# A transformer block on eight cores: the first gate and up step in full-precision products on weights as they landed

## The diff under test

The first step no longer uses split operands. Its weights are multiplied in f32 as the transfer left them (`gu_raw`), and its tokens come as plain f32 copies in a new buffer `xT`, written by ScalarE from the turned tiles. The fp32r parts of the tokens are still made, for all later steps, after the three copies. The first pair is no longer split at all. The second pair comes in two transfers of 256 KB and is split in two halves. The second step now uses the general `gate_up`, with waits for each half, and its up product goes to `gu_bank[1]`. Slot 0 of `gu_raw` is loaded again only after the first step's products. The constant products grow from 7 to 8 at the start, from 2 to 3 while the inverse deviation is awaited, from 3 to 4 while the second tile is, and two more of 256 columns follow the last turn.

```diff
-WARM_START, WARM_STATS, WARM_SCALE, WARM_NORM, WARM_TURN = 7, 2, 2, 1, 3
+WARM_START, WARM_STATS, WARM_SCALE, WARM_NORM, WARM_TURN, WARM_ROUND = 8, 2, 3, 1, 4, 2
+        xT = sb("xT", [P, K, T], F32)
@@ sync: weights
                     if i == GU_RAW_SLOTS:
-                        sp.wait_ge(first_gu_lo, 2)
+                        sp.wait_ge(gu_done, 1)
-            sp.dma_start(gu_raw[:, 0, 0:H], first[0, :, :]).then_inc(first_gu_loaded, 16)
-            sp.dma_start(gu_raw[:, 0, H:GUW], first[1, :, :]).then_inc(gu_loaded[0], 16)
-            for i in range(1, PAIRS):
+            for i in range(2):
+                sp.dma_start(gu_raw[:, i, 0:H], first[2 * i, :, :]).then_inc(half_loaded[i], 16)
+                sp.dma_start(gu_raw[:, i, H:GUW], first[2 * i + 1, :, :]).then_inc(gu_loaded[i], 16)
+            for i in range(2, PAIRS):
@@ scalar
+            def copy_turned(p):
+                i, k, ks, bank = FIRST[p]
+                act.wait_ge(turned[0], p + 1)
+                act.activation(xT[:, k:k + ks, token_tile(i)],
+                               bank[:, 0:ks * P].rearrange("p (k n) -> p k n", k=ks), ACT.Copy) \
+                    .then_inc(xT_ready[p], 1)
-            first_gu_hi(0)
-            split_turned(0, 0)
-            split_turned(0, 1)
-            first_gu_hi(1)
-            split_turned(0, 2)
-            split_gu(1)
+            for p in range(len(FIRST)):
+                copy_turned(p)
+            for p in range(len(FIRST)):
+                split_turned(0, p)
+            for half in range(2):
+                half_gu_hi(1, half)
             first_silu()
@@ tensor
                 turn(0, 2)
+                warm_up(WARM_ROUND, WARM_COLUMNS // 2)
+            def first_term(i, ks):
                 for k in ks:
                     mm = pe.matmul(first_bank[i][:, 0:2 * P], xT[:, k, token_tile(i)],
-                                   gu_w[:, 0, part, 2 * k * P:2 * (k + 1) * P],
-                                   start=(first and k == ks[0]), stop=(last and k == ks[-1]))
+                                   gu_raw[:, 0, 2 * k * P:2 * (k + 1) * P], start=(k == 0), stop=(k == K - 1))
             def first_gate_up():
                 near, far = range(K // 2), range(K // 2, K)
-                first_term(0, near, 0, xT_hi, first=True)
...
-                pe.wait_ge(xT_lo_ready[0], 3)
-                first_term(1, near, 0, xT_lo)
-                first_term(1, far, 0, xT_lo, last=True).then_inc(gu_done, 1)
+                pe.wait_ge(xT_ready[0], 1)
+                pe.wait_ge(half_loaded[0], 16)
+                first_term(0, near)
+                pe.wait_ge(xT_ready[2], 1)
+                first_term(1, near)
+                pe.wait_ge(xT_ready[1], 1)
+                pe.wait_ge(gu_loaded[0], 16)
+                first_term(0, far).then_inc(first_tile_done, 1)
+                first_term(1, far).then_inc(gu_done, 1)
+                for p in range(len(FIRST)):
+                    pe.wait_ge(xT_hi_ready[0][p], 1)
+                pe.wait_ge(xT_lo_ready[0], len(FIRST))
             first_gate_up()
-            second_gate_up()
+            gate_up(1)
@@ vector
-            first_gu_split(0)
-            split_turned(0, 0)
-            split_turned(0, 1)
-            first_gu_split(1)
-            split_turned(0, 2)
-            split_gu(1)
+            for p in range(len(FIRST)):
+                split_turned(0, p)
+            for half in range(2):
+                half_gu_split(1, half)
             first_gated()
```

More of the change, by code:

```diff
@@ L54, in block_kernel @@
     POWERS = RAW_W - DISCOUNT + 1
-    PAIRS = pairs.shape[0] + 2
+    PAIRS = pairs.shape[0] + first.shape[0] // 2 + 1
     STEPS = thirds.shape[0]
@@ L132, in block_kernel @@
         bias_loaded = sem("bias_loaded")
-        first_gu_loaded = sem("first_gu_loaded")
+        half_loaded = [sem(f"half_loaded{i}") for i in range(2)]
         gu_loaded = [sem(f"gu_loaded{i}") for i in range(GU_RAW_SLOTS)]
@@ L147, in block_kernel @@
                        for n, turns in enumerate((FIRST, SECOND))]
+        xT_ready = [sem(f"xT_ready{p}") for p in range(len(FIRST))]
         xT_lo_ready = [sem(f"xT_lo_ready{n}") for n in range(2)]
@@ L151, in block_kernel @@
         gu_hi = sem("gu_hi")
-        first_gu_lo = sem("first_gu_lo")
         gu_lo = sem("gu_lo")
@@ L182, in block_kernel, with gu_hi_count, gu_lo_count @@
         stored = sem("stored")
-        def gu_hi_count(s):
-            return s + 2
+        def gu_hi_count(s, half=1):
+            return half + 1 if s < 2 else s + 1
+        def gu_lo_count(s, half=1):
+            return half + 1 if s < 2 else s + 1
         first_bank = [gu_bank[0], sum_bank[1]]
-        def up_bank(s):
-            return (turn_bank[1], 0) if s == 1 else (gu_bank[s % GU_BANKS], T)
         def power_count(m):
@@ L222, in load_gu @@
                     if i == GU_RAW_SLOTS:
-                        sp.wait_ge(first_gu_lo, 2)
+                        sp.wait_ge(gu_done, 1)
                     else:
-                        sp.wait_ge(gu_lo, i - GU_RAW_SLOTS)
+                        sp.wait_ge(gu_lo, gu_lo_count(i - GU_RAW_SLOTS))
                     if i - GU_RAW_SLOTS == BRANCH_STEP:
@@ L231, in load_gu @@
                 else:
-                    sp.dma_start(gu_raw[:, slot, 0:GUW], pairs[i - 1 - (i > BRANCH_STEP), :, :]) \
+                    sp.dma_start(gu_raw[:, slot, 0:GUW], pairs[i - 2 - (i > BRANCH_STEP), :, :]) \
                         .then_inc(gu_loaded[slot], 16)
@@ L305, in split_turned, with half_gu_hi @@
                     .then_inc(xT_hi_ready[n][p], 1)
-            def first_gu_hi(half):
-                act.wait_ge(gu_loaded[0] if half else first_gu_loaded, 16)
+            def copy_turned(p):
[4 more added lines that the diff above has]
+                    .then_inc(xT_ready[p], 1)
+            def half_gu_hi(i, half):
+                act.wait_ge((half_loaded, gu_loaded)[half][i], 16)
                 cols = slice(half * H, (half + 1) * H)
-                act.activation(gu_w[:, 0, 0, cols], gu_raw[:, 0, cols], ACT.Copy).then_inc(gu_hi, 1)
+                act.activation(gu_w[:, i, 0, cols], gu_raw[:, i, cols], ACT.Copy).then_inc(gu_hi, 1)
             def split_gu(i):
@@ L430, in half_term @@
             def half_term(s, half, part, xT, first, last):
-                bank, at = up_bank(s) if half else (gu_bank[s % GU_BANKS], 0)
                 for k in range(K):
                     col = half * H + k * P
-                    mm = pe.matmul(bank[:, at:at + T], gu_w[:, s % GU_SLOTS, part, col:col + P], xT[:, k, :],
+                    mm = pe.matmul(gu_bank[s % GU_BANKS][:, half * T:(half + 1) * T], gu_w[:, s % GU_SLOTS, part, col:col + P], xT[:, k, :],
                                    start=(first and k == 0), stop=(last and k == K - 1))
@@ L449, in first_turns @@
                 turn(0, 2)
-            def first_term(i, ks, part, xT, first=False, last=False):
+                warm_up(WARM_ROUND, WARM_COLUMNS // 2)
+            def first_term(i, ks):
                 for k in ks:
                     mm = pe.matmul(first_bank[i][:, 0:2 * P], xT[:, k, token_tile(i)],
-                                   gu_w[:, 0, part, 2 * k * P:2 * (k + 1) * P],
-                                   start=(first and k == ks[0]), stop=(last and k == ks[-1]))
+                                   gu_raw[:, 0, 2 * k * P:2 * (k + 1) * P], start=(k == 0), stop=(k == K - 1))
                 return mm
@@ L460, in first_gate_up @@
                 near, far = range(K // 2), range(K // 2, K)
-                pe.wait_ge(xT_hi_ready[0][0], 1)
-                pe.wait_ge(gu_hi, 1)
-                first_term(0, near, 0, xT_hi, first=True)
[L464 to L479, removed]
-                pe.wait_ge(xT_lo_ready[0], 3)
-                first_term(1, near, 0, xT_lo)
-                first_term(1, far, 0, xT_lo, last=True).then_inc(gu_done, 1)
+                pe.wait_ge(xT_ready[0], 1)
[10 more added lines that the diff above has]
+                pe.wait_ge(xT_lo_ready[0], len(FIRST))
             def turn_first_h():
@@ L489, in turn_first_h @@
                 mm.then_inc(first_h_turned, 1)
[L491 to L501, removed]
             def gate_up(s):
-                pe.wait_ge(gu_hi, gu_hi_count(s))
                 if s >= GU_BANKS:
@@ L513, in gate_up @@
                 for half in range(2):
+                    if half == 0 or s == 1:
+                        pe.wait_ge(gu_hi, gu_hi_count(s, half))
                     half_term(s, half, 0, xT_hi, True, False)
                     half_term(s, half, 0, xT_lo, False, False)
-                    if half == 0:
-                        pe.wait_ge(gu_lo, s)
+                    if half == 0 or s == 1:
+                        pe.wait_ge(gu_lo, gu_lo_count(s, half))
                     mm = half_term(s, half, 1, xT_hi, False, True)
@@ L537, in fuse @@
                     else:
-                        pe.wait_ge(gu_lo, STEPS + (m - 1) // 2)
```

(17 more changed lines are left out.)

## The computation

```python
xn = layernorm(x)                                   # x: 4 x 512 x 512, f32
approx_up = xn @ up_w.T                             # 128 columns
delta = xn @ gate_w.T - local_point
acc = approx_up @ local_approx_output.T
for m in 1..6:                                      # six powers
    d = exp(log|delta| * m - discount[m]) * (sign(delta) if m is odd)
    acc += (d * approx_up * (|delta| <= 2.5 if m > 4)) @ fuse_weight[:, :, m].T
ffn = silu(xn @ ffn_gate_w.T) * (xn @ ffn_up_w.T) @ ffn_down_w.T      # 1248 wide
x = x + acc + ffn
x = x + layernorm(x) @ ((qweight - zeros) * scales).T + bias
```

## Where the time went without the edit

| | before |
|---|---|
| time, median of 2 runs | 75.0 us (74.86 to 75.12) |
| the profiled execution's own time | 75.19 us |
| its span on the slowest core (all cores) | 73.4 us (72.0 to 73.4) |
| granted TensorE clock, all cores | 1.00 |
| PE busy | 69.0 us, 94% of the span |
| DVE busy | 55.0 us, 75% |
| ACT busy | 36.2 us, 49% |
| DMA, HBM read | 12.59 MB |

### Profiler output for the unedited kernel

One profiled execution on the slowest core, in us unless ns is written; L12 is line 12 of the kernel. 1 busy time (PEld: TensorE's weight loads), 2 busy tenths in 40 slices (PEclk: granted clock), 3 DMA queues, 4 the chain that ended last, 5 costly groups with the idle time before them and its releaser, 6 DMA issues.

```text
span 73.4 us, 1193 instructions; the slowest of 8 cores (72.0 to 73.4 us)
## 1 busy us (share of the span) xinstructions
PE 69.0 (94%) x435; PEld 58.7 (80%) x435; DVE 55.0 (75%) x98; ACT 36.2 (49%) x66; POOL 10.1 (14%) x22
## 2 busy tenths in 40 slices
PE   4997899999999999999999999999999999999950
PEld 1311689999898999898999989899888888888940
DVE  0048594977776999999989778499799997377730
ACT  6200658746719797977759194754702800304000
POOL 4014101980000000000000000000000001903700
PEclk9999999999999999999999999999999999999999
DMA  0997997999999999999999981000000000000052
GB/s 0 234 156 124 381 294 219 345 292 368 335 292 328 364 324 304 320 366 319 354 345 288 268 199 67 0 0 0 0 0 9 0 0 0 0 0 0 0 214 71
DMA packets 5045, 13.18 MB, mean 180 GB/s; under 512 B 560, under 2 KB 816, under 8 KB 4912
## 3 DMA queue, kind: packets, MB, share of 16 engines
q1 hardware_dynamic: 5040, 13.11, 58.4%
HBM read 12.59 MB, written 0.52 MB: 179 GB/s over the span
## 4 chain that ended last, share of the span: by engine, by line
PE 85%; DMA 6%; DVE 3%; POOL 1%; issue 1%; SPq 1%
PE gu_bank L435 37%; PE sum_bank L412 32%; PE gu_bank L555 8%; DMA X<-x 6%; PE gu_bank L454 3%; PE sum_bank L454 2%; PE turn_bank L435 2%; PE turn_bank L419 2%; DVE bn L597 1%; POOL rstd L279 1%; DVE xhat L712 1%; DVE out_sb L756 1%; SPq L250 1%; POOL var_eps L276 0%; PE gu_bank L419 0%
## 5 line engine op out<-in xcount | busy, mean ns | idle before, releaser
L435 PE MATMUL gu_bank<-xT_hi,gu_w 128*128 128x256 f32 x152 | 22.5, 280 | 0.0
L435 PEld LDWEIGHTS gu_bank<-xT_hi,gu_w 128*128 128x128 f32 x152 | 20.2, 188 | 0.7 <-ACT gu_w L321 0.2
L412 PE MATMUL sum_bank<-down_w,hT 128*128 128x512 f32 x60 | 15.4, 392 | 0.0
L622 DVE TENSOR_TENSOR gu_w<-gu_raw,gu_w 128x1024 fp32r<-128x1024 f32 x10 | 12.2, 1221 | 2.4 <-ACT gu_w L321 2.4
L412 PEld LDWEIGHTS sum_bank<-down_w,hT 128*128 128x128 f32 x60 | 10.7, 188 | 1.9
L435 PE MATMUL gu_bank<-xT_lo,gu_w 128*128 128x256 f32 x76 | 11.9, 279 | 0.0
L321 ACT ACTIVATE gu_w<-gu_raw 128x1024 fp32r<-128x1024 f32 x10 | 10.5, 1050 | 1.0 <-DMA gu_raw<-pairs 1.0
L435 PEld LDWEIGHTS gu_bank<-xT_lo,gu_w 128*128 128x128 f32 x76 | 10.2, 188 | 0.0
L412 PE MATMUL sum_bank<-fuse_w,rT 128*128 128x512 f32 x42 | 10.1, 392 | 0.0
L412 PEld LDWEIGHTS sum_bank<-fuse_w,rT 128*128 128x128 f32 x42 | 7.8, 188 | 1.6
L276 POOL TENSOR_TENSOR var_eps<-mean_var,eps 128x1 f32<-128x1 f32 x4 | 0.8, 208 | 53.1 <-DVE mean_var L599 53.1
(11 more groups left out here) (75 smaller groups left out, 82.5 us busy)
## 6 DMA issues: line engine op xcount, KB each, us to landing
gu_raw<-pairs SPq DMA_DIRECT2D x12, 512.0 KB, 12.2
third_raw<-thirds SPq DMA_DIRECT2D x11, 256.0 KB, 11.9
q_val<-q_w SPq DMA_DIRECT2D x1, 1024.0 KB, 11.5
gu_raw<-branch SPq DMA_DIRECT2D x1, 515.5 KB, 9.4
X<-x SPq DMA_DIRECT2D x2, 256.0 KB, 3.9
gu_raw<-first SPq DMA_DIRECT2D x2, 256.0 KB, 6.6
q_zero<-q_zeros SPq DMA_DIRECT2D x1, 256.0 KB, 12.1
q_scale<-q_scales SPq DMA_DIRECT2D x1, 256.0 KB, 13.7
```

The lines of the kernel that those rows point to most:

```text
L412: mm = pe.matmul(ps, a, b, start=(first and j == 0), stop=(last and j == len(pairs) - 1))
L435: mm = pe.matmul(bank[:, at:at + T], gu_w[:, s % GU_SLOTS, part, col:col + P], xT[:, k, :], start=(first and k == 0), stop=(last and k == ...
L622: dve.tensor_tensor(lo, gu_raw[:, i % GU_RAW_SLOTS, 0:GUW], hi.bitcast(F32), ALU.subtract) \
```

## Expected

TensorE was taken to bound the kernel from the last turn on. The second step would start at 9.0 + 0.2 + 3.4 to 3.75 = 12.6 to 12.95, against 12.37, 0.2 to 0.6 us later: 75.4 us, range 74.7 to 76.0.

## Measured

New time over old: 1.108, so slower.

The changed kernel takes 83.12 us (median, 82.7 to 83.5 in 13 runs), the kernel before beside it 75.09 us: 1.108 times the time, 95% interval 1.104 to 1.111. It is slower by 8 us, where 75.4 us was forecast. The profiled execution took 83.0 us, with a span of 81.2 us on its slowest core.

The account below looks back on a forecast made before the run.

Parts of the forecast that it names:

- TensorE bounds the kernel, and the second step's start moves the end by as much: From the last turn at 8.34 us on, TensorE's waits have no gap; moving the second step's start, 12.37, moves the end equally.
- Eight full-precision products take 3.4 to 3.75 us: First step: these replace 24 split products and their waits, 3.37 us; 0.47 us each gives 3.75 us for eight.
- Two constant products behind the last turn cost 0.2 to 0.3 us: Ahead of the first step: two added products of 256 columns, priced by three that took 0.49 us.
- The second step starts 0.2 to 0.6 us later: Start of the second step on TensorE: 12.6 to 12.95 us, against 12.37 before.
- The weights and copies hold nothing up: Opening: ScalarE has the token copies ready; second-step weights are split by about 12.3 us, second half by 13.0, before wanted.
- The way to a slower time was weight loads that don't hide, 1.6 us in all and 77.1 us: First step: unhidden loads add 0.2 us or more on each of eight products; chance of slower by over 2%: 0.05.

## Review

### Why the prediction was wrong

The main cause of the 8 us is the granted clock of TensorE: it falls from 1.00 to 0.81 at about 12 us, early in the second step, and stays there to the end. The clock was down on 48 of 56 pairs of neighbouring cores in 14 runs of the changed kernel. From the second step to the last product the slowest core needs 66.4 us instead of 58.4; a step of 24 products takes 3.20 us instead of 2.81. Two cores of the same execution kept the clock, and they took 72.3 and 73.7 us, not 80 to 81. Which part of the change brings the clock down is not shown.

What the prediction said, step by step:

- **TensorE bounds the kernel, and the second step's start moves the end by as much.** The first half was right, and it is why the clock hurts so much: nothing else fills the chain. The second half is the step that failed. It took the durations of all later steps as fixed, and they were not. The trace of before showed the clock at 1.00 on all cores, and the prediction gave no term and no rival to its loss.
- **Eight full-precision products take 3.4 to 3.75 us.** They took 3.46 us, 0.43 each. The estimate from the kernel's own splitting (four part products in place of three) gave 0.47 each, 3.75 us, which is 8% too long; the lower end of 3.4 was set without a working.
- **Two constant products behind the last turn cost 0.2 to 0.3 us.** They took 0.22 us.
- **The second step starts 0.2 to 0.6 us later.** Counted from the last turn it started 0.3 us later (4.33 us against 4.03). The two cores of the changed kernel that kept their clock had spans of 72.3 and 73.7 us, within a third of a microsecond of the 72.0 to 73.4 of before. By these spans the forecast of 75.4 us would have been close without the fall; that is an estimate.
- **The weights and copies hold nothing up.** Right for the slowest core, whose products follow without a wait. One other core did wait 1.2 us for its first weights, and kept its clock (its lines stand further down).
- **The way to a slower time was weight loads that don't hide, 1.6 us in all and 77.1 us.** They hide: eight products in 3.46 us, less than even the estimate with hidden loads. (75.4 + 1.6 is 77.0.) The slower time came from elsewhere.

What brings the clock down, as far as the runs go:

- Not the added constant products. The change without them took 83.1 us with 19 of 20 pairs fallen; on the same chip the kernel before with them took 75.0 us with 2 of 40.
- Not the full-precision format as such. With the first step in fp32r, 32 products in 3.83 us in place of 3.46 us of full precision, the kernel took 83.4 us and 16 of 20 pairs fell, on a chip where 8 of 28 fell with the kernel before.
- What these slow kernels share, among other parts, is a first step that runs without a break into the second. On the slowest core of before, 24 products took 3.37 us, of which 0.56 us were waits (estimated from 0.117 us a product). With a pause of 1.2 us in the middle of the full-precision products 12 of 24 pairs fell, against 16 of 16 without it on the same chip.
- A first step without a break isn't enough on a single core, and the clock falls without one too. With the added constant products alone, three cores ran the 24 split products of the first step in 2.83 to 2.85 us, with no wait, and kept their clock; the neighbour of each had waits. And the kernel before, with its waits, lost the clock on 11 of 52 and 8 of 28 pairs on two chips. The fallen cores had mean clocks of 0.84 to 0.85 there, against 0.84 with the change, from which I estimate that most fell at 13 to 14 us, at about the same place (a mean of 0.843 over 80 us, 1.00 ahead of the fall and 0.81 behind it). By these means the change makes a fall that the kernel before already had far more frequent.
- The trace of the change has a break by accident. This is core 2, which waited for its first weights, and then core 3, its neighbour, which did not (timeline of TensorE: start us, us, work, and in brackets the idle time before it and what ended it):

```profile
7.64 0.38 PE L438 MATMUL gu_bank<-warm 128*128 128x256 bf16 x2
9.20 1.10 PE L465 MATMUL gu_bank<-gu_raw,xT 128*128 128x256 f32 x4 [1.17 <-DMA gu_raw<-first]
```

```profile
7.59 0.38 PE L438 MATMUL gu_bank<-warm 128*128 128x256 bf16 x2
7.80 1.03 PE L465 MATMUL gu_bank<-gu_raw,xT 128*128 128x256 f32 x4
```

Both kept 1.00 to the end, though core 3 streamed as densely as the cores that fell. So a core's own work doesn't decide it alone: the pair falls or keeps its clock together, and here one of the two was out of step with the other by 1.4 us. Together with the three cores above it fits a reading in which the fall is likeliest when both cores of a pair run the opening without a break. These are observations in two executions and not an experiment.

The Trainium skill, page "TensorE: Matmul & The Clock Gate", section "Seeing it yourself", describes a limiter of peak current that takes the clock to 13/16 of 2.4 GHz, 0.81. The trace agrees with the level, 0.81. It says that the whole die is taken there together; here cores 0 and 1 of the changed kernel were at 0.84 in the mean and cores 2 and 3 of the same die at 1.00, so by these runs it is pairs.

What stays open. The second pair in two halves and the new order of the second step are in every kernel that fell on most pairs of a chip on which the kernel before kept most. Alone they left the mean clock as it was (0.941 against 0.942), but on a chip where both kernels fall anyway. The falls of the changed kernel come after the second step begins, so their place doesn't rule these parts out. The new order of copies and splits on ScalarE and VectorE and the later load of `gu_raw` were never run alone. That the first step without a break is what makes the fall so frequent is therefore the best reading of the pause and of the fp32r variant, and not shown against these parts. Whether it is the current drawn was not measured at all.

### What to carry to other kernels

A kernel whose TensorE is busy throughout on all eight cores can stand near the edge of its clock; the kernel before lost it on some or all pairs on each of four further chips, and one of its ten runs on the first took 83.0 us. Ask of every change to it whether the clock of every core survives, because a change that cost 0.3 us in the first step came with 8 us behind it. A denser opening is the suspect here, and not the proven cause. Look at the spans and clocks of all cores before any line of the page, and count over several runs how many pairs have fallen. If they have, the durations of a trace at full clock are no longer the prices.

### What the runs showed of the hardware

- There is a clock between 1.2 and 2.4 GHz: 0.81 granted on 6 of 8 cores from about 12 us to the end, each step then 1.14 times as long (3.20 against 2.81 us), which is less than 1/0.81 = 1.23.
- It falls and rises by pairs of neighbouring cores, the two within 0.3 us of each other in every profiled fall. In the profiled run with the pause, cores 6 and 7 had 0.848 and 0.845, the six others 0.997 or more. With the second pair of weights in two halves alone, on another chip, the four cores of a die fell within 0.6 us (14.2 to 14.8, and 18.4 to 18.6).
- Chips differ. Of the kernel before, 8 of 28 and 11 of 52 pairs fell on two chips, and all 64 and all 44 on two others. In the profiled executions of variants on the latter two the clock came back between 33 and 48 us, with TensorE still busy; in those on the first two and on the chip of the result it stayed down to the end.
- A full-precision product of 256 columns takes 0.43 us (eight in 3.46), and its weight loads are hidden; four products of 256 columns in fp32r take 0.48 (32 in 3.83).
- More constant products in the opening didn't hurt. With them the kernel before had 2 of 40 pairs fallen, without them 11 of 52 on the same chip. Whether they help wasn't tested further.
